# Score banks, half-row peaks and stage borders in a two-layer transformer kernel

## The chip, the cores and the metric

The kernel runs on one core of one Trainium2 chip, as one program in fp32 (products by TensorE, PE below; element work by VectorE, ScalarE and GpSimd, called DVE, ACT and POOL; DMAs issued from SyncE, SP). The metric is the device time of one execution in microseconds. The kernel before was run three times: median 2681.59 us (2680.62 to 2684.33).

## What is computed

Two layers on x of 2 x 1024 tokens by 512. Each normalises the rows and adds an attention and a feed forward of the same normalised rows to x:

```python
xn = _layernorm(x, axis=-1)
x = x + _L0_attn_ref(xn, L0_attn_W_q, L0_attn_W_k, L0_attn_W_v, L0_attn_W_o) + _L0_ffn_ref(xn, L0_ffn_W1, L0_ffn_W2, L0_ffn_W3)
xn = _layernorm(x, axis=-1)
x = x + _L1_attn_ref(xn, L1_attn_Wq, L1_attn_Wk, L1_attn_Wv, L1_attn_Wo, L1_attn_lam) + _L1_ffn_ref(xn, L1_ffn_Wr, L1_ffn_Wg, L1_ffn_Wu, L1_ffn_Wd, L1_ffn_Wsg, L1_ffn_Wsu, L1_ffn_Wsd, L1_ffn_Wse)
```

The first attention has 16 heads of 32 channels over 4 key heads, all 1024 keys, and a softmax:

```python
scores = jnp.einsum('bhqd,bhkd->bhqk', Qr, Kr) / HEAD_DIM ** 0.5
weights = jax.nn.softmax(scores, axis=-1)
out = jnp.einsum('bhqk,bhkd->bhqd', weights, V_rep)
out = out.transpose(0, 2, 1, 3).reshape(b, s, d)
return out @ W_o
```

The first feed forward is silu(x W1) times (x W3), a Walsh-Hadamard transform over its 2048 channels, and W2; the kernel transforms W2 instead of the hidden rows. The second layer has a windowed differential attention and a mixture of 32 experts with 4 chosen per token, whose router reads the same normalised rows.

## The kernel before

**Stages.** Projection of q, k and v; `heads0`, the heads of the first attention; `feed_forward0`; `layer_norm` of the second layer; `route`, which makes the router's logits, chooses experts and makes the second attention's values; two rounds of `attention1`; `feed_forward1`. Each is a block of its own with a barrier between, and each engine's program in a block is written out in order. Where engines depend on each other, semaphores count finished instructions.

**`heads0`.** A head here is one of 16 heads over one chunk of 512 queries: 64 heads. Four heads make a turn (V, 16 of them), and a turn goes through the 1024 keys in eight steps of 128 (s). Two steps are called a pair below: 64 pairs, four to a turn. For the softmax's shift the kernel first computes every head's scores with queries on the partitions only to find each query's maximum ("peaks"): for each 128 queries two products of 512 keys (L629) into two PSUM banks, and one DVE reduction over the 1024 of both (L725), negated, into `neg`. Two pairs of banks, 0 to 3, alternate. Four small DMAs per head (L537) bring `neg` into a row of the queries `qp`, so that the second computation of the scores, with keys on the partitions ("score", L639, banks 4 and 5 in turn), already has it subtracted. ACT writes their exps into `probs` (L775). Per step four scores and four exps; `values` (L648) multiplies the four heads' exps with v into bank 6, one step behind. POOL adds the exps of an odd step to those of the even one (`pair`, L569), and `sums` (L659), once in two steps, multiplies by ones into bank 7, the softmax's denominators. values and sums are fp32 products on four column groups of PE, the others fp32r products of one pass. The peaks run five heads (`LEAD`) ahead of the scores.

At a turn's end ACT takes bank 6 into `oT` (L782) and, in the next turn's third step, bank 7 into `den` (L787). DVE inverts `den` in four quarters in steps 3 to 6 (L733), POOL multiplies (`norm`, L576). After each fourth turn PE projects the finished chunk with W_o (`project`, L670) in four steps of a later turn, and DVE adds it to X (L740); the last chunk's projection stands at the end.

Beside this, POOL transforms W2 (`mix`, L601, 16 operations for each of four parts of 128 columns); SP fetches and stores the parts. In the last eight steps PE does the transform's remaining factor with a Hadamard matrix (`flatten`, L679), and DVE copies it back (L744).

**`feed_forward0`** (`swiglu`). ACT rounds weights and tokens to a high part (L922, L937, L941), POOL and DVE subtract it for the low part (L947, L950, L929), and PE makes three products for each (`up` L893, `down` L907). At the start SP loads the first weights, then all of W2 (4 MB, L861). PE's first product waits for all three low parts, the third of which (L950) needs W2.

**`layer_norm` and `route`.** DVE takes the statistics of 16 tiles of X (L188, L191), then normalises them (L198); PE transposes (L212), ACT takes the high part (L226), DVE the low part (L182). Only after the block's end do the router's logits begin (L1104), then they are turned (L1111), and the 16 tiles of values follow (L1096).

## Time and profile before

| | |
|---|---|
| median of three runs | 2681.59 us |
| the profiled execution | 2685.59 us |
| its span, from first to last instruction | 2683.8 us |
| busy in the span: PE / DVE / ACT / POOL | 94% / 65% / 41% / 38% |
| mean granted clock of PE | 0.976 of full speed |
| heads of the first attention (152.5 to 698.9 us) | 546.4 us |
| no product on PE ahead of feed forward 0 (721.6 to 741.1 us) | 19.5 us |
| feed forward 0 (741.1 to 1273.8 us) | 532.7 us |
| layer norm and routing (1273.8 to 1369.3 us) | 95.5 us |
| the rest, which the change leaves alone (1369.3 to 2683.8 us) | 1314.5 us |

How to read it: all times in the profile are from one execution, the one of 2685.59 us; other runs differ by some us. A row of the timeline gives start, length, engine, line, operation, what it writes and reads, and how many like it were merged; in brackets, how long the engine had been idle before it and what ended that. PE's products overlap: their lengths say less than the distance from one start to the next.

### The profile page before, as it was taken

To read this page: it belongs to the slowest core of one execution; us is meant where nothing else is said; L and a number is where in the kernel's file an instruction comes from. 1 tells how busy PE (TensorE), PEld (TensorE's weight loads), DVE (VectorE), ACT (ScalarE), POOL (GpSimd) and SP (SyncE) were. 2 spreads that over 40 slices of the span, in tenths; PEclk is the share of its full clock that TensorE was granted. 3 is DMA by queue.
4 is the path that set the end of the run, shared out by engine and by line. 5 is a ranking of instruction groups with operands and counts; after the bars stand their busy time and mean duration, and the time that the engine had idled before them with its cause. 6 is when DMAs were issued, how large, how long until landed. Compare 5 with 4: busy or idle time off the path is not lost. (4 is left out here: it accounts for less than half of the span.)

```text
span 2683.8 us, 35815 instructions
## 1 busy us (share of the span) xinstructions
PE 2520.4 (94%) x12212; PEld 1691.8 (63%) x12212; DVE 1739.0 (65%) x3811; ACT 1113.2 (41%) x2809; POOL 1023.7 (38%) x757
## 2 busy tenths in 40 slices
PE   6899999999699999999789999979999889999998
PEld 3444444443278888887566777657777656657886
DVE  6677676665245555555648999949999823335886
ACT  1246555555223333232316777707777611111111
POOL 2348777776311111110006767615454410002442
PEclk9989999999799999999899999999999999999999
DMA  4721221202300000000312100010000098873101
GB/s 173 242 50 32 49 56 25 56 13 89 131 32 16 16 16 16 16 1 0 103 55 75 44 21 21 21 47 17 17 9 8 1 324 294 290 280 92 48 25 63
DMA packets 153639, 193.64 MB, mean 72 GB/s; under 512 B 52622, under 2 KB 98702, under 8 KB 153088
## 3 DMA queue, kind: packets, MB, share of 16 engines
q1 hardware_dynamic: 141952, 178.90, 21.0%
q0 software_dynamic: 11520, 12.64, 1.5%
q8 instruction: 89, 1.46, 0.2%
q14 instruction: 78, 0.64, 0.1%
HBM read 161.95 MB, written 54.53 MB: 81 GB/s over the span
## 5 line engine op out<-in xcount | busy, mean ns | idle before, releaser
L725 DVE TENSOR_REDUCE neg<-bank 128x1 fp32r<-128x1024 f32 x256 | 300.8, 1213 | 146.9 <-PE bank L629 146.8
L775 ACT ACTIVATE probs<-bank 128x512 f32<-128x512 f32 x512 | 289.5, 596 | 253.8 <-PE bank L639 237.4
L569 POOL TENSOR_TENSOR probs<-probs 128x1024 f32<-128x1024 f32 x128 | 301.5, 2376 | 172.5 <-PE bank L648 172.5
L1579 POOL TENSOR_SCALAR mix<-mix,sm 128x256 f32<-128x256 f32 (+1 forms) x256 | 232.6, 919 | 174.6 <-DVE sm L1477 174.3
L1520 ACT ACTIVATE ms<-ms,sm 128x256 f32<-128x256 f32 (+1 forms) x512 | 247.6, 486 | 112.5 <-DVE sm L1448 111.6
L639 PE MATMUL bank<-q_parts,k_parts 97*128 97x512 f32 x512 | 203.1, 444 | 1.7 <-ACT probs L775 0.7
L947 POOL TENSOR_TENSOR up_lo<-up_raw,up_hi 128x1024 fp32r<-128x1024 f32 x16 | 46.1, 2903 | 403.1 <-ACT up_hi L937 403.1
L1448 DVE CUSTOM_DVE_ANT_0 ms<-bank,misc 128x256 f32<-128x256 f32 (+1 forms) x512 | 184.8, 400 | 2.4
L629 PE MATMUL bank<-k_parts,q_parts 96*128 96x512 f32 x512 | 176.6, 433 | 6.9 <-DVE neg L725 4.9
L639 PEld LDWEIGHTS bank<-q_parts,k_parts 97*128 97x128 f32 x512 | 87.1, 189 | 146.3 <-ACT probs L775 122.9
L1017 DVE TENSOR_TENSOR hid<-bank,sg 128x512 f32<-128x512 f32 x64 | 44.3, 692 | 180.8 <-ACT sg L967 180.8
L893 PE MATMUL bank<-x_hi,up_hi 128*128 128x512 f32 x512 | 138.2, 392 | 20.5 <-POOL down_lo L950 20.5
L1819 POOL TENSOR_TENSOR up_lo<-up_raw,up_hi 128x1024 fp32r<-128x1024 f32 x11 | 26.2, 2380 | 333.9 <-ACT up_hi L1788 333.9
L1400 PE MATMUL bank<-pt,v 128*128 128x128 f32 x960 | 131.6, 279 | 21.7 <-ACT pt L1545 18.4
L1400 PEld LDWEIGHTS bank<-pt,v 128*128 128x128 f32 x960 | 123.5, 191 | 41.5 <-ACT pt L1545 28.4
L629 PEld LDWEIGHTS bank<-k_parts,q_parts 96*128 96x128 f32 x512 | 94.8, 199 | 82.9 <-issue 52.6
L1853 DVE SCALAR_TENSOR_TENSOR X<-bank,gshared,X 128x512 f32<-128x512 f32 x176 | 119.9, 744 | 36.3 <-PE bank L1727 31.5
L967 ACT ACTIVATE sg<-bank 128x512 f32<-128x512 f32 x64 | 38.3, 598 | 249.8 <-PE bank L893 249.7
L1379 PE MATMUL bank<-k,q 64*128 64x256 f32 (+1 forms) x1024 | 138.0, 388 | 0.1
L893 PE MATMUL bank<-x_hi,up_lo 128*128 128x512 f32 x512 | 137.7, 391 | 0.0
L893 PE MATMUL bank<-x_lo,up_hi 128*128 128x512 f32 x512 | 137.7, 391 | 0.0
L648 PE MATMUL bank<-probs,v 128*32 128x512 f32 x1024 | 137.1, 608 | 0.0
(227 smaller groups left out, 5874.2 us busy)
## 6 DMA issues: line engine op xcount, KB each, us to landing
ewg<-in_L_ffn_Wg_dram SPq DMA_DIRECT2D x32, 704.0 KB, 6.6
ewu<-in_L_ffn_Wu_dram SPq DMA_DIRECT2D x32, 704.0 KB, 7.9
ewd<-in_L_ffn_Wd_dram SPq DMA_DIRECT2D x32, 512.0 KB, 5.3
q_parts<-qk_dram SPq DMA_DIRECT2D x48, 256.0 KB, 4.3
up_raw<-in_L_ffn_W_dram SPq DMA_DIRECT2D x16, 512.0 KB, 4.4
ewd<-in_L_ffn_Wd_dram SPq DMA_DIRECT2D x32, 192.0 KB, 5.7
qk_dram<-qk_hi SPq DMA_DIRECT2D x20, 256.0 KB, 2.2
qk_dram<-qk_lo SPq DMA_DIRECT2D x20, 256.0 KB, 2.0
```

Of the source, the lines that this page charges most:

```text
L569: pool.tensor_tensor(probs[:, even, half, :], probs[:, even, half, :], probs[:, odd, half, :], ALU.add).then_inc(S["paired"], 1)
L629: mm = pe.matmul(bank[:, 2 * (n % 2) + h, :], qp[0:R, u, q * P:(q + 1) * P], kp[b][0:R, u % KV0, h * CH:(h + 1) * CH], start=True, stop=True)
L639: pe.matmul(bank[:, 4 + j % 2, :], kp[b][0:R + 1, U % KV0, s * P:(s + 1) * P], qp[0:R + 1, U % UN0, :], start=True, stop=True).then_inc(S[ ...
L648: mm = pe.matmul(bank[HD0 * j:HD0 * (j + 1), 6, :], t["v"][:, b * QB + s, j, :], probs[:, s % BUFS, j, :], start=(s == 0), stop=(s == QB - 1),
L725: dve.tensor_reduce(neg[:, U % HPT, q:q + 1], bank[:, 2 * (n % 2):2 * (n % 2) + 2, :], AX.XY, ALU.max, negate=True).then_inc(S["max"], 1)
L775: act.activation(probs[:, s % BUFS, j, :], bank[:, 4 + j % 2, :], ACT.Exp, scale=scale).then_inc(S["exps"], 1)
L893: mm = pe.matmul(bank[:, 2 * (n % 2) + m, :], w, x, start=(count == 0), stop=(count == 3 * KD - 1))
L1379: mm = pe.matmul(bank[:, 2 * (p % 2) + h, a * 2 * P:a * 2 * P + kn * P], q[rows, a, p // 4 % 3, n % 4 * P:(n % 4 + 1) * P], k_[rows, a, k0 ...
L1400: mm = pe.matmul(bank[:, PV, at:at + P], v[:, k0 + m, h * P:(h + 1) * P], pt[:, h, m * P:(m + 1) * P], start=(m == 0), stop=(m == kn - 1))
L1448: m = dve.tensor_tensor_reduce(ms[:, p % 2, h, a, 0:w], bank[:, 2 * (p % 2) + h, a * 2 * P:a * 2 * P + w], band[:, 2 * P - w:2 * P], -scal ...
L1520: ex = act.activation(ms[:, p % 2, h, a, 0:w], ms[:, p % 2, h, a, 0:w], ACT.Exp, scale=-1.0, bias=sm[:, p % 3, 2 * h + a:2 * h + a + 1], a ...
L1579: pool.tensor_scalar(mix[:, p % 2, h, 0:w], mix[:, p % 2, h, 0:w], sm[:, p % 3, 8 + h:9 + h], None, ALU.mult).then_inc(S["probs"], 1)
```

## The change

In `heads0`, peaks are made and reduced in half rows: one product, one bank of 0 to 2, one DVE reduction of 512, the first half into `neg`, the second into `neg_other`; after a head's eight halves DVE takes the minimum of the two (128 x 4) into `neg`. The scores get banks 3 to 5. PE's order is written anew for even and for odd steps. W2 is transformed in eight parts of 64 columns, in four buffers, fetched one part further ahead, with mixes in all seven slots of a period. The last turn's inversion, norm and projection go by quarters.

In `feed_forward0` W2 comes in two DMAs, the first with the two tiles needed first; PE's first products wait for their own low part only; the last group takes the second layer's statistics behind its additions. `layer_norm` and `route` become one block, `normalise_and_route`: logits are made and turned among the transposes, the values use banks 6 and 7 only, and the low part of their weights is made in four pieces after the fifteenth normalised tile.

```diff
@@ heads0
-    PERIOD, PARTS0 = 14, D // CW
+    PERIOD, PARTS0, LATER = 7, D // CW, 5
...
+    HALVES0, PER_HEAD = HEADS * SUBS * 2, 2 * SUBS + 1
...
+        other = sb(ctx, "neg_other", [P, 2, SUBS])
...
                 def fetch(j):
-                    wait(sp, F["mixed"], 16 * j)
-                    sp.dma_start(bufs[j % 2], env["ins"]["L0_ffn_W2"].rearrange("(h p) d -> p h d", p=P)[
+                    wait(sp, F["got"], 16 * j)
+                    wait(sp, F["mixed"], 16 * (j - 1))
+                    sp.dma_start(buf(j, 0), env["ins"]["L0_ffn_W2"].rearrange("(h p) d -> p h d", p=P)[
                         :, :, j * CW:(j + 1) * CW]).then_inc(F["got"], 16)
...
+                    if U == 1:
+                        fetch(1)
+                    j = (U - LATER) // PERIOD - 1
+                    if (U - LATER) % PERIOD == 0 and 0 <= j < PARTS0:
+                        store(j)
+                        if j + 2 < PARTS0:
+                            fetch(j + 2)
...
+                    for part in range(SUBS if V == TURNS - 1 else 1):
+                        cols = slice(part * P, (part + 1) * P) if V == TURNS - 1 else slice(0, CH)
+                        row = oT[:, V % (KD + 1), cols]
+                        wait(pool, S["rec"], V + 1 + part)
+                        pool.tensor_tensor(row, row, den[:, cols], ALU.mult).then_inc(S["normed"], 1)
...
-                        if j < PARTS0 and m:
-                            for n in range(16 * (m - 1) // (PERIOD - 1), 16 * m // (PERIOD - 1)):
+                        if j < PARTS0:
+                            for n in range(16 * m // PERIOD, 16 * (m + 1) // PERIOD):
                                 mix(16 * j + n)
...
-                    wait(pe, S["max"], n - 1)
-                    for h in range(2):
-                        mm = pe.matmul(bank[:, 2 * (n % 2) + h, :], qp[0:R, u, q * P:(q + 1) * P],
-                                       kp[b][0:R, u % KV0, h * CH:(h + 1) * CH], start=True, stop=True)
-                    mm.then_inc(S["peaks"], 1)
+                    if n >= 3:
+                        wait(pe, S["max"], released(n - 3))
+                    pe.matmul(bank[:, n % 3, :], qp[0:R, u, q * P:(q + 1) * P],
+                              kp[b][0:R, u % KV0, h * CH:(h + 1) * CH], start=True, stop=True).then_inc(S["peaks"], 1)
...
-                    wait(pe, S["exps"], HPT * (V * QB + s) + j - 1)
+                    wait(pe, S["exps"], HPT * (V * QB + s) + j - 2)
...
-                    pe.matmul(bank[:, 4 + j % 2, :], kp[b][0:R + 1, U % KV0, s * P:(s + 1) * P],
+                    pe.matmul(bank[:, 3 + (HPT * (V * QB + s) + j) % 3, :], kp[b][0:R + 1, U % KV0, s * P:(s + 1) * P],
...
+                        elif s % 2 == 0:
+                            peak(n)
+                            peak(n + 1)
+                            score(V, s, 0)
+                            score(V, s, 1)
+                            peak(n + 2)
+                            score(V, s, 2)
+                            peak(n + 3)
+                            if N:
+                                values((N - 1) // QB, (N - 1) % QB)
+                            peak(n + 4)
+                            score(V, s, 3)
+                        else:
+                            score(V, s, 0)
+                            peak(n + 5)
+                            score(V, s, 1)
+                            peak(n + 6)
+                            score(V, s, 2)
+                            peak(n + 7)
+                            if N > 1:
+                                sums(N // 2 - 1)
+                            values((N - 1) // QB, (N - 1) % QB)
+                            score(V, s, 3)
...
-                    dve.tensor_reduce(neg[:, U % HPT, q:q + 1], bank[:, 2 * (n % 2):2 * (n % 2) + 2, :], AX.XY, ALU.max,
-                                      negate=True).then_inc(S["max"], 1)
+                    to = other[:, U % 2, q:q + 1] if h else neg[:, U % HPT, q:q + 1]
+                    dve.tensor_reduce(to, bank[:, n % 3, :], AX.X, ALU.max, negate=True).then_inc(S["max"], 1)
+                    if q == SUBS - 1 and h == 1:
+                        wait(dve, S["max"], U * PER_HEAD + 2 * SUBS)
+                        dve.tensor_tensor(neg[:, U % HPT, :], neg[:, U % HPT, :].bitcast(F32), other[:, U % 2, :],
+                                          ALU.min).then_inc(S["max"], 1)
@@ swiglu
-            sp.dma_start(wd[:, :, :], down).then_inc(ready, 16)
+            sp.dma_start(wd[:, 0:G, :], down[:, 0:G, :]).then_inc(env["fw"]["got"], 16)
+            sp.dma_start(wd[:, G:, :], down[:, G:, :]).then_inc(ready, 16)
...
-                if c == 0 and h == 0:
-                    wait(pe, S["split"], i * 6 + 3 * a + 3)
...
                 for m in range(2):
+                    if c == 0 and h == 0:
+                        wait(pe, S["split"], i * 6 + 3 * a + m + 1)
...
         tokens_high(act, 0)
+        high(act, 0, 0, G)
         tokens_high(act, 1)
-        high(act, 0, 0, G)
...
+                if last and a == 1:
+                    for s in range(SUBS):
+                        wait(dve, S["added"], (i * 2 + a) * (NC * SUBS) + c * SUBS + s + 1)
+                        dve.bn_stats(stats[:, s, :], X[:, c * SUBS + s, :]).then_inc(env["ln"][0], 1)
@@ normalise_and_route
                 for c in range(NC):
+                    for s in range(SUBS):
+                        turn_rows(c * SUBS + s)
+                        if c and s == 1:
+                            logits(c - 1)
+                        if c and s == 3:
+                            turn_logits(c - 1)
+                logits(NC - 1)
+                values(0)
+                turn_logits(NC - 1)
+                for n in range(1, COUNTED):
                     values(n)
+                count()
+                for n in range(COUNTED, NT):
                     values(n)
...
+                pool.wait_ge(xn_ready, 2 * NT - 1)
+                for k in range(KD):
+                    pool.wait_ge(H["khi"], CREDIT + k + 1)
+                    pool.tensor_tensor(wvl[:, k, :], wv[:, k, :], wvh[:, k, :].bitcast(F32), ALU.subtract).then_inc(H["klo"], 1)
```

PE's order in the heads, away from projections. Before, from one sums group (`misc` is the ones) up to the odd step's values; the lines are those of the profile, 629 peaks, 639 scores, 648 values, 659 sums:

```order
L659 MATMUL bank<-probs,misc 32x512 x4
L629 MATMUL bank<-k_parts,q_parts 128x512 x2
L639 MATMUL bank<-q_parts,k_parts 128x512
L629 MATMUL bank<-k_parts,q_parts 128x512 x2
L639 MATMUL bank<-q_parts,k_parts 128x512
L648 MATMUL bank<-probs,v 32x512 x4
L639 MATMUL bank<-q_parts,k_parts 128x512 x2
L629 MATMUL bank<-k_parts,q_parts 128x512 x2
L639 MATMUL bank<-q_parts,k_parts 128x512
L629 MATMUL bank<-k_parts,q_parts 128x512 x2
L639 MATMUL bank<-q_parts,k_parts 128x512
L648 MATMUL bank<-probs,v 32x512 x4
```

Two scores follow, then the next sums. After the change, from inside an even step to the odd step's sums (561 peaks, 570 scores, 579 values, 590 sums):

```order
L561 MATMUL bank<-k_parts,q_parts 128x512
L570 MATMUL bank<-q_parts,k_parts 128x512
L561 MATMUL bank<-k_parts,q_parts 128x512
L579 MATMUL bank<-probs,v 32x512 x4
L561 MATMUL bank<-k_parts,q_parts 128x512
L570 MATMUL bank<-q_parts,k_parts 128x512 x2
L561 MATMUL bank<-k_parts,q_parts 128x512
L570 MATMUL bank<-q_parts,k_parts 128x512
L561 MATMUL bank<-k_parts,q_parts 128x512
L570 MATMUL bank<-q_parts,k_parts 128x512
L561 MATMUL bank<-k_parts,q_parts 128x512
L590 MATMUL bank<-probs,misc 32x512 x4
```

The odd step's values follow the sums at once, then its fourth score, two peaks and two scores. Peaks now stand singly between scores, and two of the three four-pass groups are neighbours.

DVE's order in the third pair of a turn, where both steps invert a quarter of `den`. Before (725 maxima, 733 inversions):

```order
L725 TENSOR_REDUCE neg<-bank 128x1 [waits h0_peaks,h0_shift3]
L733 RECIPROCAL den<-den 128x128
L725 TENSOR_REDUCE neg<-bank 128x1 [waits h0_peaks] x2
L733 RECIPROCAL den<-den 128x128
L725 TENSOR_REDUCE neg<-bank 128x1 [waits h0_peaks]
```

After (678 half maxima, 689 inversions, 681 the minimum):

```order
L678 TENSOR_REDUCE neg<-bank 128x1 [waits h0_peaks,h0_shift3]
L678 TENSOR_REDUCE neg_other<-bank 128x1 [waits h0_peaks]
L689 RECIPROCAL den<-den 128x128
L678 TENSOR_REDUCE neg<-bank 128x1 [waits h0_peaks]
L678 TENSOR_REDUCE neg_other<-bank 128x1 [waits h0_peaks]
L678 TENSOR_REDUCE neg<-bank 128x1 [waits h0_peaks]
L678 TENSOR_REDUCE neg_other<-bank 128x1 [waits h0_peaks]
L689 RECIPROCAL den<-den 128x128
L678 TENSOR_REDUCE neg<-bank 128x1 [waits h0_peaks]
L678 TENSOR_REDUCE neg_other<-bank 128x1 [waits h0_peaks]
L681 TENSOR_TENSOR neg<-neg,neg_other 128x4 [waits h0_max]
```

Each maximum became two, and the minimum stands behind the pair's last; the next pair's first maximum is queued behind it.

## Rows read from the trace of the kernel before

**Rows 1.** Windows: stretch, its length, busy time of PE, PEld, DVE, ACT, POOL, clock, DMA.
```profile
152.50:698.90 546.40, 536.05 (x2649) 221.10 (x2647) 346.78 (x327) 305.45 (x544) 399.25 (x207) 0.99 0.21 47
1273.80:1369.30 95.50, 74.04 (x324) 57.22 (x324) 53.64 (x160) 29.85 (x62) 5.95 (x4) 0.87 0.25 85
```

**Rows 2.** The page's costliest groups: the scores' weight loads; after the bar busy, mean, idle before.
```profile
L639 PEld LDWEIGHTS bank<-q_parts,k_parts 97*128 97x128 f32 x512 | 87.1, 189 | 146.3 <-ACT probs L775 122.9
```

**Rows 3.** Timeline of the heads, from one sums group on: start, length, instruction.
```profile
235.94 1.06 PE L659 MATMUL bank<-probs,misc 128*32 128x512 f32 x8
236.94 0.73 PE L629 MATMUL bank<-k_parts,q_parts 96*128 96x512 f32 x2
237.51 0.39 PE L639 MATMUL bank<-q_parts,k_parts 97*128 97x512 f32 x1
237.74 0.62 PE L629 MATMUL bank<-k_parts,q_parts 96*128 96x512 f32 x2
237.94 1.28 ACT L775 ACTIVATE probs<-bank 128x512 f32<-128x512 f32 x2 [1.04 <-PE bank L639]
...
241.51 0.40 PE L639 MATMUL bank<-q_parts,k_parts 97*128 97x512 f32 x1
241.84 1.06 PE L648 MATMUL bank<-probs,v 128*32 128x512 f32 x8
...
243.50 1.06 PE L659 MATMUL bank<-probs,misc 128*32 128x512 f32 x8
...
266.35 1.06 PE L659 MATMUL bank<-probs,misc 128*32 128x512 f32 x8
```

**Rows 4.** Timeline, DVE: maxima and an inversion in the heads, last additions of feed forward 0.
```profile
230.10 2.35 DVE L725 TENSOR_REDUCE neg<-bank 128x1 fp32r<-128x1024 f32 x2 [1.30 <-PE bank L629]
...
232.37 0.94 DVE L733 RECIPROCAL den<-den 128x128 f32<-128x128 f32 x1
...
233.23 2.32 DVE L725 TENSOR_REDUCE neg<-bank 128x1 fp32r<-128x1024 f32 x2
...
1271.06 2.49 DVE L1006 SCALAR_TENSOR_TENSOR X<-bank,X 128x512 f32<-128x512 f32 x4 [3.13 <-PE bank L907]
```

**Rows 5.** Timeline, POOL in the heads: adding the exps of two steps, then a mix.
```profile
243.09 4.71 POOL L569 TENSOR_TENSOR probs<-probs 128x1024 f32<-128x1024 f32 x2 [1.60 <-PE bank L648]
247.76 1.28 POOL L601 TENSOR_TENSOR w_parts<-w_parts 128x512 f32<-128x512 f32 x1
```

**Rows 6.** Timeline of the second attention, POOL and DVE.
```profile
1434.36 1.32 POOL L1572 TENSOR_TENSOR q<-tr 128x512 f32<-128x512 f32 x1 [1.11 <-DVE tr L1440]
...
1434.88 0.82 DVE L1474 SCALAR_TENSOR_TENSOR sm<-sm 128x2 f32<-128x2 f32 x1
...
1435.64 1.31 POOL L1573 TENSOR_TENSOR q<-tr 128x512 f32<-128x512 f32 x1
```

**Rows 7.** All instructions of line 1474: shortest, median, longest in ns.
```profile
L1474 DVE SCALAR_TENSOR_TENSOR sm<-sm x128: 154/159/1144, 1426.8 to 2138.4; 128x2 f32<-128x2 f32 x128
```

**Rows 8.** Timeline, end of the heads.
```profile
698.89 3.39 DVE L733 RECIPROCAL den<-den 128x128 f32<-128x128 f32 x4 [10.51 <-ACT den L787]
...
703.72 16.89 PE L670 MATMUL bank<-wo,oT 128*128 128x512 f32 x32 [5.53 <-issue]
```

**Rows 9.** Timeline, start of feed forward 0.
```profile
727.93 4.64 POOL L947 TENSOR_TENSOR up_lo<-up_raw,up_hi 128x1024 fp32r<-128x1024 f32 x2 [24.31 <-ACT up_hi L937]
...
741.10 2.07 PE L893 MATMUL bank<-x_hi,up_hi 128*128 128x512 f32 x4 [20.49 <-POOL down_lo L950]
```

**Rows 10.** Timeline, layer norm and the first values product.
```profile
1273.83 1.28 ACT L218 ACT_TABLE_LOAD   x1 [6.63 <-PEq L1046]
1273.86 9.59 DVE L188 BATCH_NORM_STATS2 ln_stats<-X 128x6 f32<-128x512 f32 x16 [0.32 <-PEq L1046]
...
1285.30 1.60 DVE L198 TENSOR_SCALAR xn_rows<-X,ln_mv,ln_sd 128x512 f32<-128x512 f32 x3
...
1320.96 0.50 PE L1096 MATMUL bank<-wv_hi,xn_hi 128*128 128x512 f32 x1
```

More of the change, by code:

```diff
@@ L32 @@
 HT0 = F0 // P
-CW = P
+CW = 64
 H1, KV1, HD1, SUB = 16, 4, 128, 64
@@ L580, in mix @@
                     h = 1 << st
[L581 removed]
+                    src, dst = (buf(j, st + m).rearrange("p (g two h) n -> p g two h n", two=2, h=h) for m in range(2))
                     if n % 16 == 0:
                         wait(pool, F["got"], 16 * (j + 1))
[L584 removed]
+                        wait(pool, F["stored"], 16 * (j - 1))
                     if k == 0:
@@ L706, in _ @@
-                        peaks(n + 1)
+                            score(V, s, 2)
+                            score(V, s, 3)
+                            wait(pe, S["added"], (cc - 1) * SUBS + s - 1)
+                            for k in range(4):
+                                peak(done + k)
+                        elif s % 2 == 0:
+                            peak(n)
+                            peak(n + 1)
[9 more added lines that the diff above has]
+                        else:
+                            score(V, s, 0)
+                            peak(n + 5)
+                            score(V, s, 1)
+                            peak(n + 6)
+                            score(V, s, 2)
+                            peak(n + 7)
+                            if N > 1:
+                                sums(N // 2 - 1)
+                            values((N - 1) // QB, (N - 1) % QB)
+                            score(V, s, 3)
@@ L900, in down @@
                 wait(pe, S["parts"], i * (PER * NC) + n + 1)
+                if c == 0 and h == 0:
+                    wait(pe, S["split"], i * 6 + 3 * a + 3)
                 if h == 0:
@@ new lines, in logits @@
+                def logits(c):
+                    if c == 0:
+                        pe.wait_ge(router_high, 4)
+                    pe.wait_ge(xt_taken, NT + SUBS * (c + 1))
+                    pe.wait_ge(lgT_s, c)
+                    for k in range(KD):
+                        for part, (w, x) in enumerate(((wrh, xh), (wrh, xl), (wrl, xh))):
+                            mm = pe.matmul(bank[:, 3, :], w[:, k, :], x[:, k, c * CH:(c + 1) * CH],
+                                           start=(k == 0 and part == 0), stop=(k == KD - 1 and part == 2))
+                    mm.then_inc(lgT, 1)
@@ L1123, in _, with root @@
             @block.scalar
             def _(act):
-                def take(n):
-                    act.wait_ge(H["vrows"], CREDIT + n + 1)
-                    act.wait_ge(H["wraw" if n % 2 else "woraw"], CREDIT + 16 * (n // 2))
-                    act.activation(v[:, n, :], bank[:, n % 4, 0:2 * P], ACT.Copy)
-                    act.activation(v_away[:, n % 2, :], bank[:, n % 4, 2 * P:4 * P], ACT.Copy).then_inc(H["vtaken"], 1)
-                for c in range(NC):
+                def root(c):
+                    at = slice(c * SUBS, (c + 1) * SUBS)
+                    act.wait_ge(var_done, NC + c + 1)
+                    act.activation(sd[:, 1, at], sd[:, 0, at], ACT.Sqrt).then_inc(sd_done, 1)
@@ L1138, in _, with take_values @@
                                    ACT.Copy).then_inc(lg_s, 1)
-                for n in range(6):
-                    take(n)
+                def take_values(n):
+                    act.wait_ge(H["vrows"], CREDIT + n + 1)
+                    act.wait_ge(H["wraw" if n % 2 else "woraw"], CREDIT + 16 * (n // 2))
+                    act.activation(v[:, n, :], bank[:, 6 + n % 2, 0:2 * P], ACT.Copy)
+                    act.activation(v_away[:, n % 2, :], bank[:, 6 + n % 2, 2 * P:4 * P], ACT.Copy).then_inc(H["vtaken"], 1)
+                for c in range(NC):
+                    root(c)
+                act.wait_ge(router_in, 32)
+                act.wait_ge(router_high, 2)
+                act.activation(wrh[:, :, 0:E + 1], wr[:, :, :], ACT.Copy).then_inc(router_high, 1)
+                for c in range(NC):
+                    for s in range(SUBS):
+                        take_rows(c * SUBS + s)
+                        if c and s == 3:
+                            take_logits(c - 1)
+                        if c == 2:
+                            act.wait_ge(H["kw"], CREDIT + 16)
+                            act.activation(wvh[:, s, :], wv[:, s, :], ACT.Copy).then_inc(H["khi"], 1)
+                take_turned(0)
+                take_logits(NC - 1)
+                take_values(0)
+                take_turned(1)
+                for n in range(1, COUNTED):
+                    take_values(n)
                 act.wait_ge(ex, 1)
```

328 lines of the change are left out of this document (156 added, 172 removed).

## Prediction

> **What bounds the kernel now.** I read the busy time by stretches first, for where PE is not the limit. In the heads of the first attention PE is busy for 536 of 546 us, POOL for 399, DVE for 347; between the layers PE is busy for only 74 of 95.5 [rows 1]. "Busy" hides waits shorter than a pipelined product, so next come the costliest groups: the scores' weight loads wait 146.3 us in all, 122.9 of them for ACT's exps, which hold the two score banks [rows 2]. Then the timeline of one pair of steps, from a sums group to the next: 7.56 us, and 30.41 over the four pairs of a turn; 49 of the 64 pairs run at this pace [rows 3]. A one-pass product takes about 0.235 (0.23 for one; 0.57 for two behind a four-pass group, so the first 0.34), one ahead of a four-pass group 0.33, such a group 1.00. Sixteen products and three separate groups come to some 7.33; the rest is waits for exps. So PE's order and the score banks set the pace there. Elsewhere PE sits idle 20.5 us ahead of feed forward 0 [rows 9], 5.5 ahead of the last projection [rows 8] and 11.5 until the second layer's first normalised row [rows 10].
>
> **The pair of steps on PE.** In the new order sums and values stand side by side, one exit and one entry fewer: two exits of 0.34, two entries of 0.33, twelve plain products of 0.23 to 0.235, three groups of 1.00: 7.10 to 7.16. I take 7.10. With three banks a score waits for the exp three back, which bites only in a turn's first pair, where ACT takes the old turn's output in between: 0.25. POOL starts adding two steps' exps 1.25 after values (241.84 to 243.09) and needs 4.71 [rows 3, 5]: done at 5.96 after values, and the sums want it at 6.10. The mixes are halved and doubled in number; 1.28 for 512 elements against 4.71 for two of 1024 is 2.1 ns an element, so about 0.74 for 256 (an estimate), two or three a pair, done before POOL's next start at 8.35. Only where three meet the norm (1.28, its size), in 4 of 14 turns, does POOL come 0.7 late: 0.2 a turn. Four pairs: 3 x 7.10 + 7.35 + 0.2 = 28.85 against 30.41, times 49/4: **minus 19**. Bounds: minus 13 if a pair lasts 7.22, minus 25 if groups side by side cost less.
>
> **The same pair on DVE.** It now has eight halves and one minimum. No row shows a half. Two rows of 1024 take 2.35, four 512-element reads of PSUM 2.49, the next starting 0.07 before one ends: 1.14 and 0.60 each [rows 4]. The nearest row gives 0.60, half of a long one 0.57; I take 0.60 to 0.61. With inversions at 0.86 [rows 4] the fullest pair, a turn's third, holds 4.9 + 1.7, under 7.10: DVE has the time. What counts is when the minimum comes. Counted from the odd step's values, the left-over score starts at 1.00, the first peak at 1.34, its maximum 0.43 later (score 237.51, exp 237.94 [rows 3]), at 1.77. Eight halves and two inversions without a gap end at 1.77 + 7 x 0.61 + 2 x 0.86 + 0.68 = 8.44 (8.37 with 0.60), so the minimum is ready at **8.40 to 8.47**. POOL starts its next addition at 7.10 + 1.25 = **8.35**.
>
> A DVE instruction with two operands in SBUF stands still while POOL works: the second attention's 128x2 one has a median of 0.159, but took 0.82 at 1434.88, until POOL's own 1.32 had ended, and 1.144 at worst [rows 6, 7]. The minimum has that form. It would wait till 8.35 + 2.36 = 10.71; the next maximum starts at 10.9, and the next pair's fourth peak, whose bank that maximum holds, goes out at 11.65 instead of 9.85. That is 1.8, and 0.2 more in the crowded pair behind. It applies in ten turns (not the first, which inverts nothing, nor three with projections, nor the last two): **plus 20**. Bounds: 0 if the minimum comes 0.1 earlier or the pair lasts that much longer, plus 40 if the second pair's, ready at 8.1, is caught too. I take 20: the walk puts POOL ahead. The Trainium skill, "SBUF — State Buffer", section "Who interferes with whom", says that DVE with two SBUF inputs and a POOL operation that reads SBUF exclude each other, the later one waiting for the whole instruction. By that rule the sum below is minus 22; by the median row alone, 0.16 for every minimum, it is minus 42. The slow rows agree with the page.
>
> **Other edits in the heads.** The lead's 40 halves and 5 minima take 25.5 on DVE where 20 rows were; a projecting step still waits for the same 1024 columns twice: 0 for both, inside the bounds above. W2 in 64-column parts gives SP twice the fetches and stores, each a period ahead of its use, so SP's queue covers them. fetch(1) now stands among the first heads' shifts; if its cover is gone the first scores wait for late shifts, once, a few us at most: 0. **At the end** four inversions take 3.39, the norm follows, and the projection starts at 703.72 [rows 8]. Now the first quarter is inverted after 0.9 and scaled after some 0.5 more (1.28 less 384 elements): start at 700.3, **minus 3.4**. The other quarters hide under the projections.
>
> **Feed forward 0.** POOL has up_lo's first half at 727.93 + 2.32 = 730.25; PE starts at 741.10, behind down_lo, which waited for all of W2 [rows 9]. Now the first product waits for the first half alone. The second half comes at 732.6, when PE is still on the first twelve products (four take 2.07). down_lo is late next, at 735 to 737; down comes after 48 products, over 11 us in. **Minus 10.8** (10 to 11).
>
> **Between the layers.** Sixteen statistics cost DVE 9.59 behind the last add [rows 10]. Now twelve lie under PE's last products; four and their aggregation, some 2.8, come ahead of the block, which starts that much later. The root's table load (1.28 [rows 10]), until now hidden under the statistics, and the short steps around it, some 1.3, follow: 1273.85 + 2.8 + 2.6 = 1279.2 for the first normalised row, against 1285.30: **minus 6.1** (5 to 7). The logits move in among the transposes. From the first normalised row to the first values product pass 35.7 [rows 10]. In a round of four rows PE now has four sets of transposes (2.4, estimated from 16 sets at DVE's pace), twelve logit products (2.8), and some 1.7 of waiting for ACT's two copies before the logits can be turned: 6.9. First logits at 6.4, the fourth set done at 6.4 + 3 x 6.9 + 2.8 = 29.9, and 3 more for a round at the low clock, where four products take 2.07 [rows 9]. About 33: **minus 3** (minus 7 to plus 3). The sixteen values behind it cost what they did, and hide DVE's routing chain (DVE is busy 54 of 95.5 [rows 1]).
>
> **Sum.** -19 + 20 - 3.4 - 10.8 - 6.1 - 3 = -22.3. The profiled execution took 2685.6 around a span of 2683.8, 4.0 above the median of 2681.6; taken off that median: **2659**.
>
> **Rivals.** (A) The minimum slips in ahead of POOL: DVE's chain is 0.1 shorter, or PE's pair longer. For it: the margin is no larger than my walk's error. Minus 42: 2639. (B) The second pair's minimum, 0.25 ahead of POOL in my walk, is caught as well: another 20, 2679, hardly a change. (C) Slower: the minimum is not let in between POOL's operations but waits until POOL has nothing queued, through both additions and two mixes, to 8.35 + 4.71 + 1.48 = 14.5. The peak then goes out at 15.4, 5.6 late, ten times: -42 + 56 = +14, **2695**. It decides wherever a POOL operation stands right behind the one that blocks. Against it: POOL's next operation was issued at 1435.64, and DVE's small one still ended at 1435.70 [rows 6]. (D) The change does not do what its order promises: a pair still lasts 7.5, since a wait I do not see replaces the one for exps. Then POOL starts at 8.75, no minimum is caught, and only the other terms are left: minus 23, 2658, the forecast's time by another way.
>
> **Numbers.** Forecast 0.40, A 0.30, D 0.12, B 0.08, C 0.05, and 0.05 for a stage between the layers that I mis-sized. The forecast's own range, its bounds added as independent errors, is 2649 to 2669, A's 2629 to 2649. Most of both, with D: 2633 to 2674. A measurement of this kernel tells apart about 0.2%, 5.4 us: faster means below 2676.2. Forecast, A, D and half of the small cases lie there, 0.88; most of B within, 0.05; C and the rest above, 0.07.
>
> **What would show it.** In the heads: sums groups 7.1 apart from the second to the third pair of a turn, 9 where a minimum was caught, with one minimum in four lasting over 1 us and the others 0.16 to 0.7. PE's first product of feed forward 0 some 9 us after that stage's start; the first normalised row 5.6 after the last add, the first values product 33 behind it. I am wrong if the minima are all short, if a pair without inversions takes 7.5, or if minima outlast a whole addition.

## The result, and the profile after

The changed kernel takes **2693.94 us** (median of seven runs) where the kernel before took 2681.59: a ratio of 1.0057, 95% interval 1.0036 to 1.0078. It is slower by 0.4 to 0.8%; 2659 was forecast, and the range ended at 2674. The profiled execution (2694.19) spans 2692.3 us, 8.5 more than the one before.

The stretches that answer to [rows 1], read first, say where to look. The columns are as there; the first line runs from the heads' first score to just ahead of their last inversions, the second from the end of feed forward 0's last additions through the values products:

```profile
150.20:734.50 584.30, 534.33 (x2647) 240.97 (x2645) 424.20 (x620) 288.45 (x544) 408.77 (x271) 0.95 0.21 44
1293.90:1376.30 82.40, 71.85 (x324) 56.84 (x324) 44.57 (x142) 29.35 (x68) 6.66 (x7) 0.92 0.30 99
```

The heads last 38 us longer, while PE's busy time hardly changes (536 before): PE now stands idle for 50 us of them, not for 10, and its granted clock is 0.95 of full speed where it was 0.99. The stretch between the layers is 13 us shorter. The costliest groups name what PE waits for; the scores' weight loads, in the second row, answer to [rows 2]:

```profile
L561 PEld LDWEIGHTS bank<-k_parts,q_parts 96*128 96x128 f32 x512 | 103.7, 203 | 130.7 <-DVE neg L678 83.3
...
L570 PEld LDWEIGHTS bank<-q_parts,k_parts 97*128 97x128 f32 x512 | 99.8, 198 | 96.1 <-issue 57.5
```

The wait for exps has nearly gone, as the three score banks promised: 22.9 us of the 96.1 are put down to ACT, where it was 122.9. In its place PE waits for DVE's maxima. The timeline shows where. A minimum is called caught below when it lasts longer than its 0.16 us because POOL is working. The rows go from the sums of a turn's first pair to those of its fourth; the minimum that ends the third pair is caught, and the stretch behind it, from the third sums to the fourth, is called a caught third pair (L590 sums, L579 values, L561 peak, L496 POOL's addition, L681 the minimum):

```profile
244.54 1.06 PE L590 MATMUL bank<-probs,misc 128*32 128x512 f32 x8
...
258.60 1.06 PE L590 MATMUL bank<-probs,misc 128*32 128x512 f32 x8
...
260.70 4.68 POOL L496 TENSOR_TENSOR probs<-probs 128x1024 f32<-128x1024 f32 x2 [0.25 <-PE bank L579]
260.74 2.35 DVE L681 TENSOR_TENSOR neg<-neg,neg_other 128x4 fp32r<-128x4 f32 x1
...
263.74 0.51 PE L561 MATMUL bank<-k_parts,q_parts 96*128 96x512 f32 x1 [1.39 <-DVE neg L678]
...
267.36 1.06 PE L590 MATMUL bank<-probs,misc 128*32 128x512 f32 x8
```

Two undisturbed pairs lie between 244.54 and 258.60, 7.03 each, where [rows 3] had 7.56. At 260.70 POOL begins its addition, 0.04 us ahead of the minimum, which lasts 2.35 instead of 0.16; the stretch to the next sums is 8.76 long. That is the forecast's mechanism, and nearly its size (1.70 more where 1.8 was said). But all 64 minima together are

```profile
L681 DVE TENSOR_TENSOR neg<-neg,neg_other x64: 161/166/7853, 130.3 to 687.1; 128x4 fp32r<-128x4 f32 x64
```

and the longest, 7.853 us, is outside the forecast. It is this one:

```profile
393.05 2.11 POOL L530 TENSOR_TENSOR w_parts<-w_parts 128x256 f32<-128x256 f32 x3
...
394.55 7.85 DVE L681 TENSOR_TENSOR neg<-neg,neg_other 128x4 fp32r<-128x4 f32 x1
395.12 1.28 POOL L505 TENSOR_TENSOR oT<-oT,den 128x512 f32<-128x512 f32 x1
...
396.37 4.65 POOL L496 TENSOR_TENSOR probs<-probs 128x1024 f32<-128x1024 f32 x2
...
400.98 1.40 POOL L530 TENSOR_TENSOR w_parts<-w_parts 128x256 f32<-128x256 f32 x2
...
403.05 0.79 PE L561 MATMUL bank<-k_parts,q_parts 96*128 96x512 f32 x1 [5.69 <-DVE neg L678]
```

The minimum begins in the last of three mixes and ends at 402.40, when POOL has run the scaling, two additions and two more mixes without a pause; PE waits 5.69 for the next peak's bank. A second one, 6.50 from 665.35 on, stands in the same pair of the turn 28 pairs later.

The largest loss is elsewhere, in the three blocks of two projecting pairs and the pair behind them: 48.33, 46.58 and 47.36 us, where each took 38.96. First a projecting step (projection L670, maxima L725) of the kernel before:

```profile
336.54 0.94 DVE L733 RECIPROCAL den<-den 128x128 f32<-128x128 f32 x1
...
336.68 3.70 PE L670 MATMUL bank<-wo,oT 128*128 128x512 f32 x8 [0.41 <-DVE neg L725]
...
337.40 1.16 DVE L725 TENSOR_REDUCE neg<-bank 128x1 fp32r<-128x1024 f32 x1
```

and the same step after the change (projection L602, maxima L678, inversion L689):

```profile
333.85 0.94 DVE L689 RECIPROCAL den<-den 128x128 f32<-128x128 f32 x1
...
334.70 0.63 DVE L678 TENSOR_REDUCE neg<-bank 128x1 fp32r<-128x512 f32 x1
335.25 0.67 DVE L678 TENSOR_REDUCE neg_other<-bank 128x1 f32<-128x512 f32 x1
...
335.98 6.75 PE L602 MATMUL bank<-wo,oT 128*128 128x512 f32 x8 [1.62 <-DVE neg_other L678]
```

Before, the projection waited for the first of two maxima, and the inversion and the second ran under it. Now it waits for all four halves with the inversion among them: 1.62 instead of 0.41. And it takes 6.75 us instead of 3.70: from 335.31 to 342.14 the granted clock was 0.5, the lower of the two levels that these traces hold. The windows tell what such a fall costs. The first two lines are caught third pairs with and without a fall, the other three the second projecting pair of each block:

```profile
196.81:206.98 10.17, 8.76 (x41) 3.89 (x40) 9.17 (x13) 4.20 (x9) 7.95 (x7) 0.83 0.04 2
228.41:237.18 8.77, 7.38 (x42) 3.44 (x41) 8.73 (x12) 4.28 (x9) 7.75 (x7) 1.00 0.04 1
320.74:342.65 21.91, 17.96 (x57) 7.24 (x56) 8.57 (x13) 4.34 (x8) 6.04 (x4) 0.84 0.25 49
478.19:497.07 18.88, 14.92 (x57) 6.15 (x56) 8.54 (x13) 4.34 (x8) 6.03 (x4) 1.00 0.02 0
624.12:644.54 20.42, 16.45 (x58) 6.80 (x57) 8.58 (x13) 4.34 (x8) 6.04 (x4) 0.92 0.02 1
```

A mean of 0.83 over 10.17 us is 3.4 us at the lower level, and that pair is 1.4 longer than its like; 0.84 over 21.91 is 7 us at the lower level, for 3.0. From the first sums to the last the clock was low for about 55 us; before, the mean there is 1.00, as the rows in experiment 5 show.

The stages behind the heads went as forecast or better; these rows answer to [rows 8, 9, 10]:

```profile
734.58 3.39 DVE L689 RECIPROCAL den<-den 128x128 f32<-128x128 f32 x4 [11.07 <-ACT den L745]
...
736.28 16.56 PE L602 MATMUL bank<-wo,oT 128*128 128x512 f32 x32 [2.39 <-POOL oT L505]
...
760.06 4.68 POOL L911 TENSOR_TENSOR up_lo<-up_raw,up_hi 128x1024 fp32r<-128x1024 f32 x2 [21.56 <-ACT up_hi L899]
...
1298.46 1.43 DVE L1237 TENSOR_SCALAR xn_rows<-X,misc,ln_sd 128x512 f32<-128x512 f32 x3
...
1327.93 1.09 PE L1120 MATMUL bank<-wv_hi,xn_hi 128*128 128x512 f32 x4
```

Feed forward 0's first product starts at 762.47, 26.19 behind the last projection's start, where it was 37.38. Set side by side (starts in us; a stage's change is the difference of two neighbouring distances):

| mark | before | after | change of the stage that ends there | forecast |
|---|---|---|---|---|
| first peak | 127.63 | 124.77 | -2.9 (no edit there) | - |
| first sums | 167.55 | 161.39 | -3.3 | 0 |
| last sums | 696.26 | 731.95 | **+41.9** | +1 |
| last projection | 703.72 | 736.28 | -3.1 | -3.4 |
| feed forward 0, first product | 741.10 | 762.47 | -11.2 | -10.8 |
| its last product | 1270.63 | 1290.69 | -1.3 | 0 |
| second layer, first transpose | 1286.04 | 1299.04 | -7.1 | -6.1 |
| first values product | 1320.96 | 1327.93 | -6.0 | -3 |
| end | 2683.8 | 2692.3 | +1.5 | 0 |

The 41.9 of the heads come apart by the distances between sums groups: 48 pairs by their undisturbed pace -21.9; ten caught third pairs +23.9 above it (17.0, and 6.9 for the fall of the clock in five of them); the two pairs with the long minima +14.1; nine pairs in the three blocks +25.4; the tail +0.3.

### The profile page after: what moved, and what is told of

Same layout as the page of the kernel before. It is cut to its first block and busy times, and to the rows that moved or that the text cites. A ratio compares the mean times of both kernels' runs of the same rounds, so it can differ in the third digit from the quotient of the medians.

```text
span 2692.3 us, 36261 instructions
## 1 busy us (share of the span) xinstructions
PE 2515.2 (93%) x12212; PEld 1711.3 (64%) x12212; DVE 1818.3 (68%) x4137; ACT 1095.3 (41%) x2815; POOL 1036.3 (38%) x827
## 5 line engine op out<-in xcount | busy, mean ns | idle before, releaser
L733 ACT ACTIVATE probs<-bank 128x512 f32<-128x512 f32 x512 | 274.1, 602 | 302.2 <-PE bank L570 296.8
L496 POOL TENSOR_TENSOR probs<-probs 128x1024 f32<-128x1024 f32 x128 | 301.5, 2374 | 200.2 <-PE bank L579 199.6
L561 PE MATMUL bank<-k_parts,q_parts 96*128 96x512 f32 x512 | 216.0, 458 | 34.2 <-DVE neg L678 31.6
L678 DVE TENSOR_REDUCE neg<-bank 128x1 fp32r<-128x512 f32 x256 | 172.1, 672 | 78.0 <-PE bank L561 76.4
L570 PE MATMUL bank<-q_parts,k_parts 97*128 97x512 f32 x512 | 197.5, 435 | 1.4 <-ACT probs L733 0.4
L561 PEld LDWEIGHTS bank<-k_parts,q_parts 96*128 96x128 f32 x512 | 103.7, 203 | 130.7 <-DVE neg L678 83.3
L678 DVE TENSOR_REDUCE neg_other<-bank 128x1 f32<-128x512 f32 x256 | 173.9, 679 | 4.3 <-PE bank L561 3.8
L570 PEld LDWEIGHTS bank<-q_parts,k_parts 97*128 97x128 f32 x512 | 99.8, 198 | 96.1 <-issue 57.5
L1494 PEld LDWEIGHTS bank<-pt,v 128*128 128x128 f32 x960 | 123.5, 191 | 41.3 <-ACT pt L1639 28.4
L579 PE MATMUL bank<-probs,v 128*32 128x512 f32 x1024 | 142.3, 629 | 0.7 <-ACT probs L733 0.7
```

What stands on the lines that cost most here:

```text
L496: pool.tensor_tensor(probs[:, even, half, :], probs[:, even, half, :], probs[:, odd, half, :], ALU.add).then_inc(S["paired"], 1)
L561: pe.matmul(bank[:, n % 3, :], qp[0:R, u, q * P:(q + 1) * P], kp[b][0:R, u % KV0, h * CH:(h + 1) * CH], start=True, stop=True).then_inc(S[ ...
L570: pe.matmul(bank[:, 3 + (HPT * (V * QB + s) + j) % 3, :], kp[b][0:R + 1, U % KV0, s * P:(s + 1) * P], qp[0:R + 1, U % UN0, :], start=True, ...
L579: mm = pe.matmul(bank[HD0 * j:HD0 * (j + 1), 6, :], t["v"][:, b * QB + s, j, :], probs[:, s % BUFS, j, :], start=(s == 0), stop=(s == QB - 1),
L678: dve.tensor_reduce(to, bank[:, n % 3, :], AX.X, ALU.max, negate=True).then_inc(S["max"], 1)
L733: act.activation(probs[:, s % BUFS, j, :], bank[:, 3 + (HPT * (V * QB + s) + j) % 3, :], ACT.Exp, scale=scale).then_inc(S["exps"], 1)
```

## The experiments

**1. The heads as before, the rest as changed.** Edit: the heads' function and CW = P from the kernel before, everything else from the changed one.

> The changed kernel with the first attention's heads (and the width of the W2 parts) as before, so only feed forward 0's start and the merged normalising and routing are changed. Theory 1 (the edits outside the heads give what they promised, and the heads alone lose): the stages behind the heads are as in the changed kernel, 11.2 + 1.3 + 7.1 + 6.0 less than before: minus 26, 2656. Rival (a part of that gain is there only because the heads end otherwise, with the last projection by quarters and W2 stored earlier): minus 15 to minus 20, 2662 to 2667.

Measured 2656.49 us, ratio to before 0.9901 (0.9886 to 0.9916); against its own runs of before, 2683.56, that is minus 27. The edits outside the heads give all they promised by themselves; the heads alone lose 39 (minus 27 here against plus 12 for the whole change).

**2. The minimum with one operand.**

```
-        other = sb(ctx, "neg_other", [P, 2, SUBS])
+        other = sb(ctx, "neg_halves", [P, 2, SUBS, 2])
...
-                    to = other[:, U % 2, q:q + 1] if h else neg[:, U % HPT, q:q + 1]
-                    dve.tensor_reduce(to, bank[:, n % 3, :], AX.X, ALU.max, negate=True)...
+                    dve.tensor_reduce(other[:, U % 2, q, h:h + 1], bank[:, n % 3, :], AX.X, ALU.max, negate=True)...
...
-                        dve.tensor_tensor(neg[:, U % HPT, :], neg[:, U % HPT, :].bitcast(F32), other[:, U % 2, :], ALU.min)...
+                        dve.tensor_reduce(neg[:, U % HPT, :], other[:, U % 2, :, :], AX.X, ALU.min)...
```

> The changed kernel, with the two halves' peaks in one tile and the minimum taken by a reduction over the last axis: one operand in place of two, the same wait, the same place in DVE's order. Theory 1 (the lock): the two-operand minimum stands still while POOL works. Then all 64 now last about 0.16 us (0.3 at most), the eleven late third pairs go from 8.76 or 10.2 us to 7.06, the two long ones (14.7 and 13.5) as well, and the falls of the clock outside the projecting blocks go with them: 24 + 15 = minus 39 us, 2655. Rival 1 (DVE's chain is too long: eight halves, two inversions and a minimum): the minima are short or not, but the third pair stays at 8.7, and the time within 5 us of 2694. Rival 2 (only the two long waits are the lock's, the falls of the clock have another cause): minus 15, 2679.

Measured 2656.13 us, 0.9892 (0.9877 to 0.9907). All minima of this kernel, then one that begins just behind POOL's addition in the third pair of a turn:

```profile
L680 DVE TENSOR_REDUCE neg<-neg_halves x64: 160/161/165, 132.6 to 653.0; 128x4 fp32r<-128x8 f32 x64
```

```profile
257.78 4.74 POOL L496 TENSOR_TENSOR probs<-probs 128x1024 f32<-128x1024 f32 x2 [0.26 <-PE bank L579]
257.82 0.16 DVE L680 TENSOR_REDUCE neg<-neg_halves 128x4 fp32r<-128x8 f32 x1
```

The start is again 0.04 us behind POOL's, the wait and the place are the same, and it lasts 0.16. None of the 64 is over 0.165. The ten third pairs are at 7.05 to 7.07, the two long ones at 7.56, and the clock no longer falls outside the blocks. Rivals 1 and 2 both fall: the form of the minimum made the wait, and the falls of the clock there came from it. The edit changes the operation (a reduction for a minimum of two tiles) together with the number of operands; no run here parts the two. The blocks are as slow as in the changed kernel (47.25, 48.19, 48.17). The Trainium skill, "SBUF — State Buffer", section "Who interferes with whom", says that DVE with two SBUF inputs and a POOL operation that reads SBUF shut each other out, and that a reduction never does; 0.165 at most beside 7.853 agrees.

**3. The projection in the next peak's bank.**

```
-                            wait(pe, S["max"], released(done - 1))
-                            project(cc - 1, s - 2, 0)
+                            wait(pe, S["max"], released(done - 3))
+                            project(cc - 1, s - 2, done % 3)
...
-                            add(cc - 1, s - 2, 0)
+                            add(cc - 1, s - 2, n % 3)
```

> The changed kernel, with each of the twelve projections inside the heads written to the bank that the next peak would take, so that it waits for the maximum three back and not for the last one; the minimum is left as it is. Theory 1 (the projecting steps lose because PE stands still twice per step for DVE, once for all four maxima behind an inversion, and the clock falls in it): the wait ahead of a projection goes from 1.6 us to under 0.5, a block of two pairs from 32 to 34 us to 25 to 27, most of the falls inside the blocks go: minus 20 (15 to 25), 2674. Rival (the projecting steps lose because all four peaks stand behind the addition, so PE has no other work while DVE adds): the projection goes out earlier but the same time is lost behind it, minus 5 or less, 2690.

Measured 2681.94 us, 0.9992 (0.9981 to 1.0003). From a projecting step of it:

```profile
331.90 0.94 DVE L689 RECIPROCAL den<-den 128x128 f32<-128x128 f32 x1
...
332.25 3.60 PE L602 MATMUL bank<-wo,oT 128*128 128x512 f32 x8
```

The projection starts 0.35 behind the inversion's start, under it, with no wait worth a bracket; the first two pairs of a block take 13.33 and 15.09 instead of 14.4 and 18.9 to 21.9. That is 28.4 for the two, not the 25 to 27 expected. The three blocks lose 8.4 against before, not 25.4: their 17 is in the expected range, the kernel's 12 is not. Falls of the clock that began in a block or behind a caught minimum now ran on into ordinary pairs that had none (11 us at the lower level there), and the two pairs with the long minima took 2 us more. The rival would have 5 at most. The long minima are there again, in the same two pairs.

**4. Both edits.**

> The two edits of the one-operand minimum and of the third bank together. If the lock and the projecting steps are two separate losses, they add: minus 39 and minus 20, 2635 (2628 to 2645), and the granted clock stays at full speed from the first sums of the heads to the last but for one or two short falls. If one loss hides the other (a late minimum only matters because the projecting block has used up DVE's lead, or the other way round), the sum is less: 2650 or more.

Measured 2636.54 us, 0.9822 (0.9808 to 0.9835), as expected. Neither loss hides the other: the edits together give 57 us, more than the 38 and 12 that each gave alone. The falls of the clock that ran on into ordinary pairs in experiment 3 are not there. About 14 us of low clock are left, all in the third pair of the blocks (11.84, 13.27 and 12.07, in the kernel before 8.98).

**5. And the inversions where DVE waits for PE.** On top of experiment 4:

```
-                        if cc and V % QT0 == 1 and 2 <= s < 2 + SUBS:
+                        adds = cc and V % QT0 == 1 and 2 <= s < 2 + SUBS
+                        if adds:
+                            if s >= 3:
+                                invert(V - 1, s - 3)
                             add(cc - 1, s - 2, n % 3)
                         maximum(n)
                         maximum(n + 1)
-                        if V and 3 <= s < 3 + SUBS:
+                        if V and 3 <= s < 3 + SUBS and not adds:
                             invert(V - 1, s - 3)
```

> The one-operand minimum and the third bank, and besides in the projecting steps the inversion of a quarter of the sums ahead of DVE's addition of the projected row, where DVE waits for PE, and not between the second and third maximum. Theory 1 (what the projecting blocks still lose is PE waiting for the third maximum behind an inversion of 0.94): a projecting step with an inversion gets 0.8 to 0.9 shorter, three in each of three blocks, and the one fall of the clock left in each block goes: minus 8 to 14 against the kernel with two edits, 2626 (2622 to 2630). Rival (the loss is that all four peaks wait behind DVE's addition, and DVE's maxima are the chain, wherever the inversion stands): the falls stay and the gain is under 3 us, 2634 or more.

Measured **2630.14 us**, 0.9802 (0.9790 to 0.9815), the fastest here. The gain on experiment 4 is 6.4, under the 8 expected but twice the rival's, and the time is just above the 2630 at which the expected range ended. In a projecting step:

```profile
321.45 3.60 PE L602 MATMUL bank<-wo,oT 128*128 128x512 f32 x8
...
322.29 0.94 DVE L687 RECIPROCAL den<-den 128x128 f32<-128x128 f32 x1
...
325.08 0.69 DVE L694 TENSOR_TENSOR X<-X,bank 128x512 f32<-128x512 f32 x1 [1.85 <-PE bank L602]
```

The inversion lies under the projection. Each block takes 38.23, under the 38.96 of before. But the 0.8 to 0.9 that each projecting step was to save is not there: the two projecting pairs stay at 13.33 and 15.08, and the whole gain is in the pair behind them, 9.83 instead of 11.84 to 13.27. There a wait of PE of 0.84 us for a maximum is gone, and with it the fall of the clock that came behind it. From the first sums to the last, the kernel before, the changed one, experiment 2 and this one, a line each:

```profile
167.55:696.26 528.71, 519.33 (x2588) 214.07 (x2587) 336.91 (x317) 296.68 (x529) 392.94 (x205) 1.00 0.21 49
```
```profile
161.39:731.95 570.56, 521.21 (x2594) 233.99 (x2593) 414.79 (x604) 280.56 (x530) 402.69 (x269) 0.95 0.21 45
```
```profile
163.31:697.90 534.59, 508.83 (x2595) 230.62 (x2594) 362.98 (x604) 280.14 (x530) 403.19 (x269) 0.97 0.22 48
```
```profile
161.28:667.01 505.73, 494.55 (x2594) 226.21 (x2593) 363.05 (x604) 279.93 (x530) 403.38 (x269) 1.00 0.24 51
```

With the waits taken away the clock is back at 1.00, and the loop is 23.0 shorter than before: the forecast's minus 19 without any of its additions. DVE's busy time of the changed kernel, 415, holds 52 us of minima that stood still; the one-operand form gives them back.

**6. Why two minima wait so long: the scaling first.**

```
                         pair(V, s)
+                        if V and s == QB - 1:
+                            norm(V - 1)
                         slot = (V * QB + s) // 2
...
-                        if V and s == QB - 1:
-                            norm(V - 1)
```

> The changed kernel, with POOL's scaling of the old turn's rows put ahead of the W2 mixes of its pair and not behind them; the two-operand minimum stays. It asks why two minima (7.85 and 6.50 us, both begun while the last of three mixes ran, with the scaling and both additions right behind) are not let in at the end of one POOL operation as the other caught ones are. Theory M (a minimum that begins while a mix runs is passed over until POOL has nothing queued): it still begins in a mix, with a mix or an addition behind: the two long waits stay, over 6 us each, the pairs behind them 13 to 15 us, the time as the changed kernel's, 2690 to 2697. Theory N (it is the change from a mix to the scaling that it misses): let in after 0.7 to 1.5 us, no minimum over 2.4, the two pairs at 7.1 to 8.8, minus 11 to 14, 2681.

Measured 2696.53 us, 1.0062 (1.0043 to 1.0080), as the changed kernel. Two minima of this kernel, both begun while a mix ran:

```profile
245.19 1.42 POOL L530 TENSOR_TENSOR w_parts<-w_parts 128x256 f32<-128x256 f32 x2
245.42 1.20 DVE L681 TENSOR_TENSOR neg<-neg,neg_other 128x4 fp32r<-128x4 f32 x1
246.59 4.73 POOL L496 TENSOR_TENSOR probs<-probs 128x1024 f32<-128x1024 f32 x2
```

```profile
389.66 2.11 POOL L530 TENSOR_TENSOR w_parts<-w_parts 128x256 f32<-128x256 f32 x3
389.90 7.87 DVE L681 TENSOR_TENSOR neg<-neg,neg_other 128x4 fp32r<-128x4 f32 x1
391.74 4.65 POOL L496 TENSOR_TENSOR probs<-probs 128x1024 f32<-128x1024 f32 x2
```

Theory N falls: the scaling's place does not matter. M holds for the two long ones, but the first of these rows narrows it: passed over at the end of the first mix, let in ahead of the addition. There POOL was in time for the addition and waited for PE: it starts 0.18 behind the end of the values products, as at 260.70 in the changed kernel. With three mixes it is late, and starts 0.85 behind them.

**7. Two mixes in those two pairs.**

```
-                            for n in range(16 * m // PERIOD, 16 * (m + 1) // PERIOD):
+                            sooner = slot % 28 in (26, 27)
+                            for n in range(16 * m // PERIOD + (sooner and m == 6),
+                                           16 * (m + 1) // PERIOD + (sooner and m == 5)):
```

> The changed kernel, with one of the three W2 mixes of the two pairs in which the long minima stood moved one pair earlier, so that POOL does two additions, two mixes and the scaling there, as in the other turns. Theory P (a minimum is passed over only where POOL's operations follow one another without a pause from the mixes into the next pair's additions, and three mixes and the scaling make POOL late enough for that): POOL stands still shortly ahead of the additions, the two minima last 0.2 to 1.3 us, the two pairs 7.1 to 8.8 us, minus 11 to 14, 2681. Theory Q (the form of those mixes, the last stage of a part, holds DVE out): they still begin within such a mix and last over 6 us, the time within 4 us of the changed kernel's 2694.

Measured 2679.47 us, 0.9993 (0.9984 to 1.0002), 14.5 less than the changed kernel. The same minimum, and what POOL does:

```profile
394.19 1.27 POOL L505 TENSOR_TENSOR oT<-oT,den 128x512 f32<-128x512 f32 x1
...
394.30 1.18 DVE L683 TENSOR_TENSOR neg<-neg,neg_other 128x4 fp32r<-128x4 f32 x1
...
395.45 2.38 POOL L496 TENSOR_TENSOR probs<-probs 128x1024 f32<-128x1024 f32 x1
```

No minimum of this kernel lasts over 2.36, and the two pairs take 7.00 and 7.02 instead of 14.71 and 13.45. The addition again starts 0.18 behind the values products. One mix of 0.7 us, moved from where POOL was late to where it had time, is worth 14. Theory P foretold this. Theory Q is not put to the test, though: here the minimum begins in the scaling, not within a mix. In experiment 6 the caught minima that began within a mix of a part's last stage were the two long ones, and those that began within other mixes were let in after 1.20 at most; the stage and the lateness come together there.

POOL's being late is not enough by itself. Three mixes and the scaling meet a third time, in the changed kernel at 432.36, and there too the addition is late, 0.98 behind the values products. Yet the minimum takes 0.16:

```profile
432.36 2.25 POOL L530 TENSOR_TENSOR w_parts<-w_parts 128x256 f32<-128x256 f32 x3
433.85 0.16 DVE L681 TENSOR_TENSOR neg<-neg,neg_other 128x4 fp32r<-128x4 f32 x1
434.57 1.27 POOL L505 TENSOR_TENSOR oT<-oT,den 128x512 f32<-128x512 f32 x1
```

It begins at 433.85, in a pause of 0.08 us of POOL's ahead of the third mix (433.78 to 433.86).

## Why the prediction was wrong

- **The undisturbed pair: right.** 7.00 to 7.06 was measured for a forecast of 7.10, 7.36 for a turn's first pair where 7.35 was said; minus 22 for minus 19.
- **Plus 20 for the caught third pairs: right in mechanism, place and size.** The start 0.04 behind POOL's, ten of them, 1.70 each for a forecast of 1.8. What the step left out is the fall of the clock that PE's wait brought in half of them: 24 in all.
- **Rival C, at 0.05: too low.** Its price of 5.6 was met, but by two minima and not by ten; that its time of 2695 was met as well is luck, since other terms made most of it. Of the 64 minima 30 were caught: 28 were let in at the end of the first or second POOL operation, and two waited for POOL to be done. The row that I held against it [rows 6] is one boundary between two POOL operations, and POOL was not late there. The forecast had the pairs with three mixes and the scaling in hand ("does POOL come 0.7 late"), priced them at 0.2 a turn, and did not ask what a late POOL does to the minimum. Plus 14; the forecast's own sign of being wrong, a minimum that outlasts a whole addition, was seen twice.
- **"a projecting step still waits for the same 1024 columns twice: 0 for both": the step that failed.** It cost 25, the largest part of the 35 us between the forecast of minus 22 and the measured plus 12; the long minima are 14 of them. Two halves are as many columns as one row, but the projection, in bank 0, now waits for all four halves of a step; before, the inversion and one row ran under it. Experiment 3 gives back 17 of it by taking the wait ahead of the projection away, experiment 5 another 8 by moving the inversion. I had argued from a count of columns and put no row of a projecting step beside it.
- **No term for the clock.** Every wait was priced at its length. The first sums to the last hold 55 us at the lower level where before there were none; by 1.4 to 1.5 us for 3.4, as the windows have it, some 24 of the 42 us are that, by estimate. They are spread over the terms above.
- **Ahead of, and behind, the heads: right.** -3.1, -11.2 and -7.1 for -3.4, -10.8 and -6.1. The logits gave -6.0, near the end of their range (-7 to +3), not the middle. The lead gave -3.3 for a forecast of 0: between 154 and 160 us PE's clock was 0.97, before 0.50, so the first steps ran faster.

```profile
154.00:160.00 6.00, 5.74 (x18) 2.60 (x16) 3.67 (x3) 2.88 (x5) 0.00 (x0) 0.50 0.06 3
```
```profile
154.00:160.00 6.00, 6.00 (x32) 3.06 (x31) 4.69 (x9) 3.78 (x8) 3.51 (x2) 0.97 0.06 3
```

## What to carry to other kernels

Where DVE combines two small SBUF tiles beside a busy POOL, write both parts into one tile and reduce over it: no wait, and here 38 us. When buffers are cut finer, look for every place that drains all of them before it goes on (here the projection's bank), and read the rows of that place; a column count hides which work had lain under it. Price a wait of PE at more than its length where its clock may fall behind it.

## What the runs showed of the hardware

A two-operand DVE instruction of 0.16 us stood still for up to 7.87, through six POOL operations in the changed kernel and seven in experiment 6; there and in experiment 3 it did so in the same two pairs, at 7.85 to 7.87 and 6.49 to 6.52, so it is no matter of chance. It was let in where POOL waited for PE ahead of an addition. But it was also let in where one POOL operation followed another without a pause: in the changed kernel between two additions (eleven times, 2.34 to 2.36) and between an addition and a mix (six times, 0.60 to 0.65), and once in experiment 6 between two mixes (0.47 at 515.14). Why it was not let in between the two additions at 396.37 stays open.

The granted clock, at 0.5 or 1.0 throughout these traces, fell behind single waits of PE of 1.39 to 1.41 us, but not behind all of them: of ten caught third pairs alike five had a fall in the changed kernel, and three in experiment 3, two of these in other pairs. It also fell behind shorter waits that followed one another, 0.32, 0.19 and 0.84 us in experiment 4's pairs behind the projections; in experiment 5, without the 0.84, it did not fall there. What decides between them was not tried.
